# Four last units of a routed transformer kernel without routing, and eight heads' values to a bank

**Profile.** How to read it: one execution, slowest core, us unless ns; L and a number is a source line. 1 busy time by engine, 2 the same in 40 slices (tenths; PEclk the granted TensorE clock), 3 DMA queues, 4 the chain that set the end, 5 groups by cost and what they waited for, 6 DMA issues and landing times.

```text
span 1696.5 us, 45414 instructions
## 1 busy us (share of the span) xinstructions
PE 1350.6 (80%) x14409; PEld 834.1 (49%) x14409; DVE 1303.0 (77%) x3854; ACT 1088.7 (64%) x2558; POOL 1011.5 (60%) x1416
## 2 busy tenths in 40 slices
PE   2788887888888878888898889988889868875631
PEld 1244444455455545555565555655556545554531
DVE  5688898878877897889988898899878857743421
ACT  1387786667677767777676667777677656642321
POOL 1223335733574878577866678577855783686573
PEclk9999999999999989999999999999999989987766
DMA  4766665567677777777667667677667765656763
GB/s 103 174 157 154 151 161 134 149 146 174 154 185 167 178 176 178 173 176 171 176 173 168 154 160 182 165 186 180 178 171 190 186 172 146 175 167 172 212 198 100
DMA packets 447672, 283.04 MB, mean 167 GB/s; under 512 B 33772, under 2 KB 436750, under 8 KB 447438
## 3 DMA queue, kind: packets, MB, share of 16 engines
q1 hardware_dynamic: 412334, 237.12, 57.2%
q0 software_dynamic: 16384, 33.59, 7.3%
q10 hardware_dynamic: 18720, 9.44, 1.9%
HBM read 171.75 MB, written 108.18 MB: 165 GB/s over the span
## 4 chain that ended last, share of the span: by engine, by line
POOL 30%; DVE 20%; PE 20%; issue 18%; DMA 6%; SPq 3%; ACT 2%; POOLq 0%; DVEq 0%; ACTq 0%
POOL slot_dram L696 10%; DVE mx L1657 9%; POOL y_in L717 6%; PE ps_job L1109 4%; PE ps_s L1243 3%; POOL ln_rs L662 2%; DMA k_stk<-part_dram 2%; PE ps_q L1082 2%; POOL qk_part L743 2%; DMA h_blk<-slot_dram 2%; POOL qk_rest L739 2%; POOL x L729 1%; PE ps_q L1097 1%; DVE h_mid L1429 1%; PE ps_q L1065 1%
## 5 line engine op out<-in xcount | busy, mean ns | idle before, releaser
L1657 DVE TENSOR_REDUCE mx<-ps_s 128x2 f32<-128x512 f32 x1024 | 656.0, 683 | 104.2 <-PE ps_s L1243 103.0
L894 ACT ACTIVATE prob<-ps_st 128x512 f32<-128x512 f32 x1024 | 557.6, 595 | 98.8 <-PE ps_st L1249 96.5
L1243 PE MATMUL ps_s<-k_stk,q_stk 51*128 51x256 bf16 x2048 | 357.0, 279 | 133.7 <-DVE mx L1657 75.8
L1249 PE MATMUL ps_st<-q_stk,k_stk 53*128 53x256 bf16 x2048 | 351.7, 278 | 4.9 <-ACT prob L894 4.6
L1109 PE MATMUL ps_job<-prob,v_ext 128*32 128x256 f32 x4096 | 293.3, 406 | 27.4 <-issue 10.3
L1243 PEld LDWEIGHTS ps_s<-k_stk,q_stk 51*128 51x128 bf16 x2048 | 140.3, 95 | 329.5 <-DVE mx L1657 205.4
L696 POOL DMA_INDIRECT slot_dram<-h_row,slot x256 | 255.9, 1000 | 70.9 <-issue 65.4
L717 POOL DMA_INDIRECT y_in<-y_dram,slot x224 | 223.0, 995 | 78.3 <-issue 51.9
L836 ACT ACTIVATE o_sb<-ps_job 128x256 f32<-128x256 f32 x256 | 97.2, 379 | 176.0 <-PE ps_job L1109 172.4
L1109 PEld LDWEIGHTS ps_job<-prob,v_ext 128*32 128x32 f32 x4096 | 116.9, 113 | 133.1 <-issue 38.1
L739 POOL TENSOR_TENSOR qk_rest<-qk_f,qk_part 128x512 f32<-128x512 f32 x64 | 74.5, 1164 | 161.2 <-ACT qk_part L927 160.9
(11 more groups left out here) (206 smaller groups left out, 2642.3 us busy)
## 6 DMA issues: line engine op xcount, KB each, us to landing
w_q<-in_we SPq DMA_DIRECT2D x376, 128.0 KB
h_blk<-slot_dram SPq DMA_DIRECT2D x50, 512.0 KB, 5.0
part_dram<-qk_part SPq DMA_DIRECT2D x128, 192.0 KB
q_stk<-part_dram SPq DMA_DIRECT2D x128, 192.0 KB
k_stk<-part_dram SPq DMA_DIRECT2D x128, 192.0 KB
y_dram<-y_sb SPq DMA_DIRECT2D x46, 512.0 KB, 3.2
part_dram<-qk_part SPq DMA_DIRECT2D x128, 128.0 KB
mod_in<-row_dram SPq DMA_DIRECT2D x64, 192.0 KB
```

The lines of the kernel that those rows point to most:

```text
L894: sc.activation(prob[:, (k ^ 1) % 8, :], ps_st[k % 2][:], ACT.Exp).then_inc(exp_done, 1)
L1243: mm = pe.matmul(ps_s[j % 2][:, t * S:(t + 1) * S], q_stk[us.tri][r0:r0 + R_BIAS, hp, t * P:(t + 1) * P], k_stk[us.tri][r0:r0 + R_BIAS, hp ...
L1249: mm = pe.matmul(ps_st[k % 2][:, t * S:(t + 1) * S], k_stk[ut.tri][r1:r1 + R_MAX, hp, t * P:(t + 1) * P], q_stk[ut.tri][r1:r1 + R_MAX, hp, ...
L1657: dve.tensor_reduce(mx[:, hp // 4, :, 4 * par + hp % 4], ps_s[j % 2][:].rearrange("p (t s) -> p t s", s=S), AX_X, ALU.max).then_inc(max_do ...
```

**Timings so far.**

- time, median of 3: 1688.88 us (1684.69 to 1690.55)
- profiled execution, its own time: 1699.3 us
- profiled execution, span: 1696.5 us
- PE busy: 1350.6 us (80%)
- DVE busy: 1303.0 us (77%)
- ACT busy: 1088.7 us (64%)
- POOL busy: 1011.5 us (60%)
- 700 to 1000 us: PE, DVE, ACT, POOL busy: 262.6, 261.0, 213.2, 206.9 us
- 1600 to 1640 us: PE, DVE, ACT, POOL busy: 15.4, 7.7, 8.9, 29.9 us
- granted TensorE clock, 700 to 1000 us: 0.96 of full
- granted TensorE clock, 1600 to 1697 us: 0.66 of full
- start of the last exponential of scores (L894): 1516.2 us

**Computes.**

```python
for l in range(2):
    # sa .. gb: six modulation rows per sequence, (silu(c) @ wmod)
    h = layernorm(x) * (1 + ca) + sa
    x = x + ga * attention(h)     # softmax(q k / sqrt(8) [+ slope*dist in layer 0]) v, times Wo
    h = layernorm(x) * (1 + cb) + sb
    logits = h @ router           # [tokens, 16]
    w, i = top2(logits)           # weights sum to 1
    # each expert: 128 -> 2 x 64 -> 64 -> 128
    y = sum_k w[k] * (silu(h @ Wg[i[k]]) * (h @ Wu[i[k]])) @ Wd[i[k]]   # layer 0: clipped, with biases
    if l == 1:
        y += sigmoid(h @ sg) * ((silu(h @ Sg) * (h @ Su)) @ Sd)
    x = x + gb * y
```

**Patch.** The group of four last units is dropped: units 60 to 63 are not scattered, grouped into blocks or gathered. Their tokens go through all 16 experts in 32 slots, each slot one half of a unit's tokens and four experts, and the two chosen experts' weights, zero for the other fourteen, scale the activations before the sum over experts. The slots stand in the steps from END + 44 on, the first 16 every second step. The weights of all experts of the second layer are loaded once into buffers of the attention that are free by then. The gathers of the eighth group stand 7 steps earlier.

In the attention of all units, the values of eight heads are summed in one bank: two heads share 32 rows (16 each), by value tiles that are zero in the other head's 16 columns. There are two such sums in place of four, two copies out of PSUM in place of four, four transposes in place of eight, and one normalisation in place of two. The ring of exponentials has 12 places in place of 8, and the columns of Wv and rows of Wo are reordered to match.

```diff
-SIZES = [8] * 6 + [6, 6, 4]
+
+SIZES = [8] * 6 + [6, 6]
...
-TAIL = NG - 2
+TAIL = NG - 1
+DENSE = sum(SIZES)
 LATE = TAIL - 1
 RING = 4
 LANES = 2
 PLAN = 9
+PROBS = 12
...
-        SCATTER[last + 92 + n * 3 // 2 if late < 2 else END + (31, 90)[late - 2] + n] = (UNIT_AT[g] + n // 4, n % 4)
+        SCATTER[last + 92 + n * 3 // 2 if late < 2 else END + 31 + n] = (UNIT_AT[g] + n // 4, n % 4)
     for i in range(PIECES[g]):
         QUAD[last + 150 + 64 * (i // 3) + (0, 22, 42)[i % 3] if late < 0 else
-             END + (-106 + 16 * i, -8 + 12 * i, 56 + 8 * i, 112 + 8 * i)[late]] = PIECE_AT[g] + i
+             END + (-106 + 16 * i, -8 + 12 * i, 56 + 8 * i)[late]] = PIECE_AT[g] + i
     for i in range(SIZES[g]):
-        first = last + 286 + 8 * i if late < 0 else END + (-2 + 5 * i, 58 + 4 * i, 107 + 4 * i, 152 + 4 * i)[late]
+        first = last + 286 + 8 * i if late < 0 else END + (-2 + 5 * i, 58 + 4 * i, 100 + 4 * i)[late]
         apart, lag = (2, 13) if late < 0 else (1, 9)
         for j in range(2 * TT):
             GATHER[first + apart * j] = (UNIT_AT[g] + i, j)
         COMBINE[first + lag] = UNIT_AT[g] + i
-assert len(QUAD) == PIECE_AT[NG] and len(SCATTER) == len(GATHER) == 4 * UNITS and len(COMBINE) == UNITS
+assert len(QUAD) == PIECE_AT[NG] and len(SCATTER) == len(GATHER) == 4 * DENSE and len(COMBINE) == DENSE
 STEPS = max(COMBINE) + 8
+
+
+QUARTER = 4
+RUN = TT * E // QUARTER
+SLOTS = (UNITS - DENSE) * RUN
+PLAIN = 2 * RUN
+ALONE = SLOTS - RUN
+SLOT = {END + 44 + 2 * n if n < PLAIN else END + 76 + n - PLAIN: n for n in range(SLOTS + 1)}
...
+class Part:
+
+
+    def __init__(self, n):
+        self.n = n
+        self.unit = Unit(DENSE + n // RUN)
+        self.d, i = n // RUN, n % RUN
+        self.t, self.c = i // (RUN // TT), i % (RUN // TT)
+        self.half = TT * self.d + self.t
+        self.last = self.c + 1 == RUN // TT
+        self.bank = n % 2 if n >= ALONE else 0
+        self.before = None if n in (0, ALONE + 1) else n - 1 if n <= ALONE else n - 2
...
-JOBS = {0: [("av0", 32, 0)], 1: [("sh1", 81, 0)], 2: [("o_t1", 50, 0)], 4: [("av1", 36, 0)],
-        5: [("h_t", -27, 0), ("ctx_t", 53, S)], 6: [("max_t1", 22, 0), ("h2_t", 70, S)],
-        7: [("rank", 87, 0), ("owner", 103, P), ("sh_dn", 87, S)], 8: [("av2", 40, 0)], 9: [("qk", -23, 0)],
-        10: [("wo", 58, 0), ("router", 74, S)], 11: [("sh0", 75, 0)], 12: [("av3", 44, 0)],
-        14: [("max_t0", 14, 0), ("v", 14, S)], 15: [("o_t0", 47, 0)]}
+
+JOBS = {0: [("sh1", 80, 0)], 3: [("h_t", -29, 0), ("ctx_t", 51, S)], 4: [("av0", 36, 0)], 6: [("max_t1", 22, 0), ("h2_t", 70, S)],
+        7: [("rank", 87, 0), ("owner", 103, P), ("sh_dn", 87, S)], 9: [("qk", -23, 0)],
+        10: [("wo", 58, 0), ("router", 74, S)], 11: [("sh0", 75, 0)], 12: [("av1", 44, 0)],
+        14: [("max_t0", 14, 0), ("v", 14, S)], 15: [("o_t", 47, 0)]}
...
-        prob = sb("prob", [P, 8, 2 * S])
-        o_sb = [sb(f"o_sb{i}", [P, H // 4, S]) for i in range(2)]
-        den_r = sb("den_r", [P, TT, H])
+        prob = sb("prob", [P, PROBS, 2 * S])
+        o_sb = [sb(f"o_sb{i}", [P, 2, S]) for i in range(2)]
+        den_r = sb("den_r", [P, TT * H])
...
+        dense_gu_w = [floats(k_stk[1]), floats(k_stk[2])]
+        dense_down_w = floats(q_stk[2]).rearrange("p (e d) -> p e d", d=D)
+        dense_buf = floats(q_stk[0]).rearrange("p (i e f) -> p i e f", i=4, f=F)
+        dense_th, dense_act = [dense_buf[:, i] for i in range(2)], [dense_buf[:, 2 + i] for i in range(2)]
+        dense_act_t = sb("dense_act_t", [P, 2 * P])
+        dense_sum = sb("dense_sum", [P, TT, D])
+        share = [sb(f"share{i}", [P, TT, E]) for i in range(2)]
+        h2_dense = [b[:, i * S:(i + 1) * S] for b in (qk_f, qk_rest) for i in range(2)]
+        ps_gu = [ps_st[0], ps_job[0]]
+        dense_y = ps_st[1][:, 0:D]
...
+                if step == END + 12:
+                    sp.wait_ge(st_mm, (UNITS - 2) * H)
+                    dense_weights(0)
+                if step == END + 28:
+                    sp.wait_ge(st_mm, (UNITS - 1) * H)
+                    dense_weights(1)
+                    dense_down()
...
+                    head = u.no * H + (k ^ 1)
+                    if head >= PROBS:
+                        sc.wait_ge(av_mm, (head - PROBS) // 8 + 1)
+                    sc.activation(prob[:, head % PROBS, :], ps_st[k % 2][:], ACT.Exp).then_inc(exp_done, 1)
...
+            def dense(step):
+
+                k = part_at(step, 1)
+                if k:
+                    sc.wait_ge(dense_t_mm, k.n + 1)
+                    if k.n:
+                        sc.wait_ge(dense_down_mm, k.n)
+                    sc.activation(dense_act_t[:], ps_gu[k.bank][:, 0:2 * P], ACT.Copy).then_inc(dense_t_ok, 1)
+                k = part_at(step, 0)
+                if k:
+                    sc.wait_ge(dense_gu_mm, k.n + 1)
+                    if k.n >= 2:
+                        sc.wait_ge(dense_act_ok, k.n - 1)
+                    gate = ps_gu[k.bank][:].rearrange("p (e c) -> p e c", c=2 * F)[:, :, 0:F]
+                    sc.activation(dense_th[k.n % 2], gate, ACT.Tanh, scale=0.5).then_inc(dense_th_ok, 1)
...
-            def probs_values(u, g):
-
-                pe.wait_ge(exp_done, u.count(16, 4 * g + 4))
-                if g == 0:
+            def probs_values(u, r):
+
+                pe.wait_ge(exp_done, u.count(16, 8 * r + 8))
+                if r == 0:
                     pe.wait_ge(v_ok, u.count(1, 1))
-                for kt in range(TT):
-                    for i in range(4):
-                        h = 4 * g + i
-                        mm = pe.matmul(columns(f"av{g}")[32 * i:32 * i + 32, 0:S], v_ext[u.par][:, kt, h, :],
-                                       prob[:, h % 8, kt * S:(kt + 1) * S], start=kt == 0,
-                                       stop=kt == TT - 1, skip_group_check=True)
+                for b in range(2):
+                    for kt in range(TT):
+                        for i in range(4):
+                            mm = pe.matmul(columns(f"av{r}")[32 * i:32 * i + 32, 0:S], v_ext[u.par][:, kt, 8 * r + 2 * i + b, :],
+                                           prob[:, (u.no * H + 8 * r + 4 * b + i) % PROBS, kt * S:(kt + 1) * S],
+                                           start=b == 0 and kt == 0, stop=b == 1 and kt == TT - 1, skip_group_check=True)
                 mm.then_inc(av_mm, 1)
 
-            def out_transpose(u, t):
-                pe.wait_ge(o_ok, u.count(4, 4))
-                for g in range(H // 4):
-                    mm = pe.transpose(columns(f"o_t{t}")[:, g * P:(g + 1) * P], o_sb[u.par][:, g, t * P:(t + 1) * P], ident[:])
+            def out_transpose(u):
+                pe.wait_ge(o_ok, u.count(2, 2))
+                for t in range(TT):
+                    for r in range(2):
+                        mm = pe.transpose(columns("o_t")[:, (2 * t + r) * P:(2 * t + r + 1) * P],
+                                          o_sb[u.par][:, r, t * P:(t + 1) * P], ident[:])
                 mm.then_inc(ot_mm, 1)
...
+            def dense(step):
+
+                k = part_at(step, 1)
+                if k:
+                    pe.wait_ge(dense_act_ok, k.n + 1)
+                    for p in range(QUARTER // 2):
+                        mm = pe.transpose(ps_gu[k.bank][:, p * P:(p + 1) * P],
+                                          dense_act[k.n % 2][:, 2 * p:2 * p + 2].rearrange("p e f -> p (e f)"), ident[:])
+                    mm.then_inc(dense_t_mm, 1)
+                k = part_at(step, 0)
+                if k:
+                    pe.wait_ge(h2_ok, k.unit.no + 1)
+                    if k.n == 0:
+                        pe.wait_ge(exp_done, S_DONE)
+                        pe.wait_ge(dense_loaded, 64)
+                    if k.before is not None:
+                        pe.wait_ge(dense_t_ok, k.before + 1)
+                    if k.bank:
+                        pe.wait_ge(top_step, 4 * UNITS)
+                        pe.wait_ge(sh_act_ok, FC * B)
+                    n = QUARTER * 2 * F
+                    pe.matmul(ps_gu[k.bank][:], h2_of(k.unit)[:, k.t * P:(k.t + 1) * P],
+                              dense_gu_w[k.c // 2][:, k.c % 2 * n:(k.c % 2 + 1) * n], start=True, stop=True).then_inc(dense_gu_mm, 1)
+                k = part_at(step, 1)
+                if k:
+                    pe.wait_ge(dense_t_ok, k.n + 1)
+                    if k.c == 0 and k.half:
+                        pe.wait_ge(dense_scaled, k.half)
+                    for p in range(QUARTER // 2):
+                        mm = pe.matmul(dense_y, dense_act_t[:, p * P:(p + 1) * P], dense_down_w[:, k.c * QUARTER // 2 + p, :],
+                                       start=k.c == 0 and p == 0, stop=k.last and p + 1 == QUARTER // 2)
+                    mm.then_inc(dense_down_mm, 1)
...
-            def normalise(u, t):
-
-                dve.wait_ge(ot_mm, u.count(2, t + 1))
```

(128 more changed lines are left out.)

62 lines of the change are left out of this document (35 added, 27 removed).

**Effect.** Slower: a run takes 2.9% more time than it did.

| | before | after |
|---|---|---|
| time, median of 10 | 1689.72 us (1682.79 to 1700.46) | 1737.75 us (1731.27 to 1756.95) |
| ratio | | 1.0292 (95% interval 1.0255 to 1.0330) |
| profiled execution, span | 1696.5 us | 1742.9 us |
| start of the last exponential | 1516.2 us | 1541.1 us |
| from there to the end | 180.3 us | 201.8 us |

The kernel became 48 us slower where I forecast 41 us faster. The two traces place the loss at two points of about equal size: the exponentials end 25 us later, and the end behind them is 21.5 us longer. A trace is one execution; these two took 1699.3 and 1745.0 us, 10 and 7 us above their medians.

The account below looks back on a forecast made before the run. TensorE and VectorE together were taken to bound the middle, Pool's indirect transfers and DRAM round trips the end. Gains of 12 us in the middle and about 29 us in the tail gave 1648 us, range 1622 to 1678.

Parts of the forecast that it names:

- What is saved outweighs the lumps, 12 us net: Attention of all units: fewer copies and transposes outweigh two 2.3 us lumps of values' matmuls, gaining 0.2 us per unit.
- my way to the slower side: Slots wait for block loads, 5.5 us each, and lumps cost 0.3 us per unit: about 1712 us; chance of slower 0.08.
- the 0.65 us of transposes: Attention, per unit: four of eight transposes go, 0.16 us each, saving 0.65 us of TensorE.
- The middle is held by TensorE and VectorE together: Long middle: TensorE is busy 262.6 and VectorE 261.0 of 300 us, at about 24 us for a unit.
- A slot takes about 4.1 us, the 32 about 127 us: End: a slot takes about 4.1 us for the first 24 and 3.6 for the last 8, together 127 us.
- 20 for the quads: End: block loads of the seventh and eighth groups, in the same queues, stall the slots by some 20 us.
- The slots begin near 1517 us: End: the first slots may start when the exponentials end, near 1517 us, long before the old last scatter.
- All of Pool's chain at the end goes: End: indirect transfers and DRAM round trips, scatters from 1601 us to last gather at 1692, go for four units.

**Why the prediction was wrong.**

The kernel became 2.9% slower, where 41 us less were forecast, for two causes of about the same size. First, packing eight heads into one bank gathered the values' matmuls of a unit into two long jobs; that alone made the kernel 20 us slower (1708.7 against 1688.5 us). Splitting the first of these jobs again, in layer 0 only and with all packing kept, brought 1690.4 us and so gave back 18.3 us, or 21 by the ratios to the kernel before. Second, the slots (the 32 pieces in which the last four units go through all experts) stand between the quads of the last routed group; the slots alone made the kernel 23 us slower (1711.2 us), and moving these quads ahead of the last slots brought the changed kernel from 1737.75 to 1711.97 us, 17 us of it behind the last exponential by the traces. That last kernel takes wrong experts for some blocks and tells about time alone.

One traced execution of each kernel shows where the time went. A head is one maximum of VectorE, in brackets is TensorE's granted clock:

| kernel | heads, 100 to 250 us | heads, 250 to 700 us | last exponential starts | from there to the end |
|---|---|---|---|---|
| before | 140 (0.99) | 326 (0.95) | 1516.2 us | 180.3 us |
| slots alone | 140 (0.99) | 329 (0.95) | 1512.0 | 196.3 |
| after | 136 (0.89) | 321 (0.90) | 1541.1 | 201.8 |
| after, quads ahead of the last slots | 140 (0.93) | 322 (0.90) | 1534.2 | 184.4 |
| packed attention alone | 141 (0.92) | 324 (0.91) | 1526.3 | 180.2 |
| after, with useless matmuls in layer 0 | 145 (1.00) | 322 (0.94) | 1523.8 | 200.4 |
| before, values' jobs moved together | 134 (0.95) | 314 (0.91) | 1564.0 | 181.1 |
| packed alone, first lump split in both layers | 149 (1.00) | 328 (0.91) | 1536.1 | 179.2 |
| packed alone, first lump split in layer 0 | 148 (0.99) | 328 (0.91) | 1513.0 | 180.4 |

The three kernels with whole packed sums and nothing added start their last exponential 20 us later, on average, than the two with the old attention. Every kernel with slots is longer behind it, by 4 to 22 us.

**What is saved outweighs the lumps, 12 us net.** The failed step, wrong in sign. The forecast named the two lumps of values' matmuls, 2.3 us each (1.93 measured at full clock), and that they delay the next scores, but gave the delay no price of its own; it put the sum of saving and delay at 0.2 us of gain per unit. With the packed attention alone the kernel lost 20.2 us, 0.3 us per unit over 64 units. That is the price my way to the slower side gave the lumps; its other half, slots of 5.5 us, did not come. Moved together in the old kernel, with their copies waiting for both of a pair, the values' jobs cost 54 us (1740.55 against 1686.7 us), and the packed kernel is 32 us faster than that, 0.5 us per unit. So the saving was real and about as large as the 0.65 us of transposes counted for it; what was missing is the cost of the lumps. It has two parts:

- VectorE's scores have two banks, so it has work for two heads, 1.37 us by 0.683 us for a maximum, and a TensorE job of 1.93 us is longer than that while the old one of 1.07 us was not. With attention alone (100 to 250 us) VectorE waited 17.9 us for scores in the kernel with the jobs moved together and 13.5 before; with the packing kept and its first lump split in layer 0 it waited 8.8 us, and 148 heads passed where the whole sums let 136 to 141 pass.
- The steps that lost their job are thin, and TensorE's clock fell there from 2.4 to 1.2 GHz: the granted clock from 100 to 250 us was 0.89 after and 0.99 before, and one next lump took 3.64 us instead of 1.93. With useless matmuls in the thin steps the clock was 1.00 and 145 heads passed, but the whole kernel gained only 4 us, inside the intervals (1733.69 us).

How the 20 us divide between the two is not shown. The split first lump takes away both; from 250 to 700 us it gained 4 to 7 heads at the same clock, which speaks for the first.

The Trainium skill, "TensorE: Matmul & The Clock Gate", section "A second HAM failure mode: psum-queue depth-cycling", describes a matmul kernel whose short idles between groups make the clock swing between its two levels, with the cost paid between bursts. This trace agrees in the swing: between the unit's last lump (180.6 us) and the drop behind 187 us TensorE was never idle for more than 0.73 us. The cost is seen here in the matmuls themselves, 3.64 us for the lump that followed.

**The middle is held by TensorE and VectorE together.** Right, and I drew the wrong conclusion from it. Both were busy for 87% of the stretch from 700 to 1000 us, and each waits for the other in turn. By the split lump, what counts then is how evenly the work is laid: 0.65 us less per unit was worth less than one job twice as long. I also read the middle in layer 1 alone. There the packed kernels did 403 to 407 heads from 700 to 1300 us and the old attention 407 and 409, so little was lost. By 1300 us the three traces with whole packed sums are 10 heads behind the two with the old attention, on average, and 7 of these they lost before 700 us, in layer 0, which no row of the forecast showed.

**A slot takes about 4.1 us, the 32 about 127 us.** Right. In the trace after three slots begin at 1569.88, 1573.83 and 1577.77 us, 3.9 us apart:

```profile
1569.88 1.11 PE ps_st L1341 x2
...
1573.83 1.11 PE ps_st L1341 x2
...
1577.77 1.10 PE ps_st L1341 x2
```

From the first slot's matmul (1555.3 us) to the last one's product (1694.5) it is 139 us, quads included; I had 127 and 20 for the quads. In the kernel with the slots alone the last product ended at 1659.8 us, where the forecast's terms give 1665: a later start (1524.0 instead of 1517 us) and cheaper quads made up for each other.

**The slots begin near 1517 us.** Missed by 38 us in the changed kernel. The exponentials ended 25 us later because of the middle, and the first slot began another 14 us after the start of the last of them. In TensorE's queue it stood behind a quad's matmuls (3.68 us), the shared expert's and the last values' lump.

**All of Pool's chain at the end goes.** The failed step of the end: the path, not the price of the slots. The chain goes for the last four units, but the group of six before them keeps its 24 gathers, and these wait for the group's last quad. That quad's activation and product stood behind the last slot (1694.5 us); product, store, 24 gathers at 1.25 us and the last landing took until 1735 us, the rest until 1742.9. I let the quads delay the slots and never asked what the slots do to the quads, though both stand in one queue. These 48 us are what separates the end of the slots from the end of the kernel, and they are the same with the slots alone (1659.8 to 1708.3 us). Not all of it is cured by the order: with the quads ahead, the end was still 4 us longer than in the kernel before (184.4 against 180.3 us). Eight gathers still stood behind the last slot. And from 1642 to 1667 us, with the quads gone from between the slots, the granted clock was 0.51 and the slots came every 5.1 us.

**What to carry to other kernels.**

- When a change merges small jobs on an engine that feeds another through two buffers, price the longest job against the time those buffers cover, and not only the sum. Merge the results (banks, copies) but leave the matmuls in their old, spread places.
- When new work is threaded into queues that still carry old work with a long tail behind it (here a store and 24 gathers), put the old work first. Ask for each of the old pieces what it releases, and what a lone chain of new work does to the clock once the old work is out of it.
- A moved job takes its bank with it. To split the first lump in both layers, half of the shared expert's work was put one step later, in the other bank; TensorE then waited 40.9 us for that bank from 700 to 1250 us, 388 heads passed from 700 to 1300 us instead of 403 to 407, and nothing was gained in all (1709.87 us). With the split in layer 0 alone and that work left in place, 1690.4 us.

**What the runs showed of the hardware.**

- TensorE's clock fell to 1.2 GHz in a stretch where it was never idle for more than 1.35 us: from 100 to 250 us, with attention alone, the granted clock was 0.99 with four values' jobs per unit, 0.89, 0.92 and 0.93 with two packed ones, 0.95 with two unpacked ones, and 0.99 to 1.00 when useless matmuls or the split first lump filled the thin steps.
- A chain that goes from engine to engine ran at half clock while nothing else was on TensorE: with the quads moved ahead of the last slots the granted clock was 0.51 from 1642 to 1667 us and a slot came every 5.1 us, against 3.9 us at full clock (1569 to 1582 us of the changed kernel's trace).
- Extra TensorE work can make a stretch faster: 145 heads in 150 us with the useless matmuls, 136 to 141 in three traces without. Over the whole kernel the difference was 4 us, inside the two intervals.
- A longer job costs at an equal clock too: at 0.90 to 0.91 from 250 to 700 us, 328 heads passed in both traces with the split lump and 321 to 324 in the three with the whole one.
